# Reordering the opening of an eight-core attention and feed-forward kernel: transposes, projection units, slice loads and the rotation's table

## What was changed

The order of the first 24 units changes, and with it the lists of all engines. Tile 3 is transposed between step 7 and step 8 of unit 0; units 0 and 1 are now both values units; the warm-up matmuls ahead of unit 0 drop from 12 to 5. On VectorE the copy of tile 3 moves ahead of the statistics of tile 4, and the first rotation moves behind the statistics of tile 9. On GpSimd's queue the keys of head 1 are loaded behind tile 5 (before: tile 6), the queries of head 0 behind tile 7 (before: tile 8). SyncE loads the first part of the table when tile 9 has landed (before: tile 3), the second when head 1's queries have (before: tile 7), the third when tile 11 has (before: tile 10), the last when tile 15 has. The other moves on ScalarE follow the new order and are left out here.

```diff
@@ -102,10 +102,10 @@
 
 UNITS = []
 
-UNITS += [("V", 0, 0), ("K", 0, 0), ("V", 0, 1), ("K", 1, 0), ("V", 0, 2), ("Q", 0, 0)]
-UNITS += [("V", 0, 3), ("K", 0, 1), ("K", 1, 1), ("V", 0, 4), ("Q", 1, 1), ("Q", 0, 1)]
-UNITS += [("K", 1, 2), ("Q", 1, 2), ("V", 0, 5), ("Q", 0, 2), ("V", 0, 6), ("V", 0, 7)]
-UNITS += [("K", 0, 3), ("Q", 1, 3), ("Q", 1, 0), ("K", 0, 2), ("Q", 0, 3), ("K", 1, 3)]
+UNITS += [("V", 0, 0), ("V", 0, 1), ("K", 0, 0), ("K", 1, 0), ("V", 0, 2), ("Q", 0, 0)]
+UNITS += [("V", 0, 3), ("K", 0, 1), ("K", 1, 1), ("V", 0, 4), ("Q", 1, 0), ("Q", 0, 1)]
+UNITS += [("Q", 1, 1), ("V", 0, 5), ("K", 1, 2), ("Q", 1, 2), ("V", 0, 6), ("Q", 0, 2)]
+UNITS += [("V", 0, 7), ("K", 0, 3), ("Q", 1, 3), ("K", 0, 2), ("Q", 0, 3), ("K", 1, 3)]
 NSTART = len(UNITS)
 for g_ in range(1, NP):
     UNITS += [("V", g_, u) for u in range(8)]
@@ -408,32 +408,37 @@
                 transpose_tile(1)
                 keep_running(8)
                 transpose_tile(2)
-                keep_running(12)
-                units(0, 1)
+                keep_running(5)
+
+                for s in range(8):
+                    unit_step(0, s)
                 transpose_tile(3)
+                for s in range(8, 16):
+                    unit_step(0, s)
                 units(1, 2)
                 transpose_tile(4)
-                units(2, 3)
+                units(2, 4)
                 transpose_tile(5)
-                units(3, 5)
+                units(4, 5)
                 transpose_tile(6)
+                units(5, 6)
                 transpose_tile(7)
-                units(5, 7)
+                units(6, 7)
                 transpose_tile(8)
                 units(7, 8)
                 transpose_tile(9)
-                units(8, 10)
+                units(8, 11)
                 transpose_tile(10)
+                units(11, 12)
                 transpose_tile(11)
-                units(10, 12)
+                units(12, 13)
                 transpose_tile(12)
-                units(12, 13)
+                units(13, 14)
                 transpose_tile(13)
-                units(13, 14)
                 transpose_tile(14)
-                units(14, 15)
+                units(14, 16)
                 transpose_tile(15)
-                units(15, NSTART - 1)
+                units(16, NSTART - 1)
 
 
                 e.wait_ge(aT, NT)
@@ -620,8 +625,8 @@
                 rstd_of(3)
                 evac_first_half(2)
                 normalize(3)
+                evac_first_half(3)
                 evac_unit(0)
-                evac_first_half(3)
                 rstd_of(4)
                 normalize(4)
                 evac_unit(1)
@@ -629,50 +634,51 @@
                 rstd_of(5)
                 normalize(5)
                 evac_unit(2)
+                evac_unit(3)
+                evac_first_half(5)
                 rstd_of(6)
-                evac_first_half(5)
                 normalize(6)
-                evac_unit(3)
                 rstd_of(7)
+                evac_unit(4)
+                evac_first_half(6)
                 normalize(7)
...
@@ -867,40 +873,40 @@
                 stats(3)
                 evac_second_half(1)
                 evac_second_half(2)
+                evac_second_half(3)
                 stats(4)
-                evac_second_half(3)
                 stats(5)
                 evac_second_half(4)
                 stats(6)
-                rotate(1)
                 evac_second_half(5)
                 stats(7)
-                rotate(3)
                 evac_second_half(6)
                 stats(8)
                 evac_second_half(7)
                 stats(9)
+                rotate(2)
+                evac_second_half(8)
+                rotate(3)
                 rotate(5)
-                evac_second_half(8)
+                evac_second_half(9)
                 stats(10)
-                evac_second_half(9)
                 stats(11)
                 rotate(7)
                 stats(12)
                 evac_second_half(10)
+                stats(13)
                 evac_second_half(11)
-                stats(13)
                 stats(14)
+                evac_second_half(12)
                 stats(15)
-                evac_second_half(12)
                 rotate(8)
                 evac_second_half(13)
+                evac_second_half(14)
                 rotate(10)
                 rotate(11)
-                evac_second_half(14)
                 rotate(12)
                 evac_second_half(15)
-                for u in (13, 15, 18, 19, 20, 21, 22):
+                for u in (14, 15, 17, 19, 20, 21, 22):
                     rotate(u)
                 e.wait_ge(dC2, 3 * 16)
                 after_exp(0)
@@ -956,21 +962,33 @@
                     e.wait_ge(dXa[a % 4], 16 * (a // 4 + 1))
                     e.tensor_tensor(out=XA[a % 4][:, :], in0=XA[a % 4][:, :], in1=BS[cb % 2][:, :], op=ALU.add).then_inc(gB, 1)
 
-
-                for t in range(NT):
+                def load_x(t):
                     if t >= 4:
                         e.wait_ge(aN, t - 3)
                     e.dma_start(out=XS[t % 4][:, :], in_=bass.AP(x_d.tensor, t * 128 * E, [[E, 128], [1, E]])).then_inc(dX[t % 4], 16)
-                    if t == 3:
-                        load_wv(0)
-                    if t == 4:
-                        load_head(wk, wk_d, 0, dWk)
-                    if t == 6:
-                        load_head(wk, wk_d, 1, dWk)
-                    if t == 8:
-                        load_head(wq, wq_d, 0, dWq)
-                    if t == 9:
-                        load_head(wq, wq_d, 1, dWq)
+
+
+                load_x(0)
+                load_x(1)
+                load_x(2)
+                load_x(3)
+                load_wv(0)
+                load_x(4)
+                load_head(wk, wk_d, 0, dWk)
+                load_x(5)
+                load_head(wk, wk_d, 1, dWk)
+                load_x(6)
+                load_x(7)
+                load_head(wq, wq_d, 0, dWq)
+                load_x(8)
+                load_x(9)
+                load_head(wq, wq_d, 1, dWq)
+                load_x(10)
+                load_x(11)
+                load_x(12)
+                load_x(13)
+                load_x(14)
+                load_x(15)
                 for g in range(1, NP):
 
                     e.wait_ge(pU, last_unit_of_pair("V", g - 1) + 1)
@@ -1053,12 +1071,13 @@
                                 in_=bass.AP(tab_d.tensor, c * 1024, [[2 * S, 128], [1, 1024]])).then_inc(dTab[c], 16)
 
                 e.dma_start(out=idn[:, :], in_=idn_d).then_inc(dC, 16)
-                e.wait_ge(dX[3], 16)
+                e.wait_ge(dX[1], 48)
                 load_tab(0)
-                e.wait_ge(dX[3], 32)
+                e.wait_ge(dWq[1], 16)
                 load_tab(1)
-                e.wait_ge(dX[2], 48)
+                e.wait_ge(dX[3], 48)
                 load_tab(2)
+                e.wait_ge(dX[3], 64)
                 load_tab(3)
                 for cst, cst_d in ((tri, tri_d), (one, one_d), (onf, onf_d)):
                     e.dma_start(out=cst[:, :], in_=cst_d).then_inc(dC2, 16)
```

More of the change, by code:

```diff
@@ L631, in _ @@
                 evac_unit(2)
+                evac_unit(3)
+                evac_first_half(5)
                 rstd_of(6)
-                evac_first_half(5)
                 normalize(6)
-                evac_unit(3)
                 rstd_of(7)
+                evac_unit(4)
+                evac_first_half(6)
                 normalize(7)
-                evac_first_half(6)
-                evac_unit(4)
+                evac_unit(5)
                 evac_first_half(7)
@@ L642, in _ @@
                 normalize(8)
-                evac_unit(5)
                 rstd_of(9)
+                evac_unit(6)
+                evac_first_half(8)
                 normalize(9)
-                evac_first_half(8)
-                evac_unit(6)
                 evac_unit(7)
                 evac_first_half(9)
+                evac_unit(8)
                 rstd_of(10)
                 normalize(10)
-                evac_unit(8)
+                evac_unit(9)
                 rstd_of(11)
                 normalize(11)
-                evac_unit(9)
                 evac_first_half(10)
+                evac_unit(10)
+                rstd_of(12)
+                evac_unit(11)
+                normalize(12)
                 evac_first_half(11)
-                rstd_of(12)
-                normalize(12)
-                evac_unit(10)
                 rstd_of(13)
@@ L663, in _ @@
                 evac_first_half(12)
-                evac_unit(11)
                 rstd_of(14)
@@ L668, in _ @@
                 evac_unit(12)
+                evac_first_half(14)
+                evac_unit(13)
                 rstd_of(15)
                 normalize(15)
-                evac_first_half(14)
-                evac_unit(13)
                 evac_unit(14)
+                evac_unit(15)
                 evac_first_half(15)
```

(2 more changed lines are left out.)

## The program it belongs to

```python
xn = layernorm(x)                       # x: 8 x 2048 x 2048, one batch element a core
q, k, v = xn @ wq, xn @ wk, xn @ wv     # 16 heads of 128
q, k = apply_rope(q), apply_rope(k)
attn = softmax(q @ k^T / sqrt(128) + causal)
scale = mean(abs(weight))
w_t = clip(round(weight / (scale + 1e-10)), -1, 1) * scale
y = x + (attn @ v) @ wo + (xn @ w_t^T + bias)
```

## The kernel as it stood

| what | value |
|---|---|
| kernel, median of 3 | 1411.27 us |
| profiled execution | 1412.06 us |
| its span (slowest core, core 1) | 1410.5 us |
| PE busy | 1393.9 us (99%) |
| DVE busy | 786.8 us (56%) |
| ACT busy | 714.7 us (51%) |
| chain that ended last | PE 94%, DMA 3%, DVE 1% |
| PE busy from 24 to 64 us | 35.66 of 40 us, DMA share 1.01 |
| PE busy from 64 to 128 us | all of it |

### Its profile

The page is one execution under the profiler, slowest core; times in us unless marked ns, Lnnn a source line. Parts: engine busy times, 40 slices in busy tenths (PEclk is TensorE's granted clock), DMA queues, the critical chain, the costliest instruction groups (busy, mean ns, idle before and its releaser), DMA issues.

```text
span 1410.5 us, 24384 instructions; the slowest of 8 cores (1404.8 to 1410.5 us)
## 1 busy us (share of the span) xinstructions
PE 1393.9 (99%) x7830; PEld 750.3 (53%) x7830; DVE 786.8 (56%) x1302; ACT 714.7 (51%) x1011; POOL 117.4 (8%) x133
## 2 busy tenths in 40 slices
PE   7999999999999999999999999999999999999999
PEld 4665744744754664574475466444444444444444
DVE  4885477477679869869977975774501001001112
ACT  5763799789667768757757766773300000000000
POOL 1100000000000000000000000000012111131232
PEclk9999999999999999999999999999999999999999
DMA  9945453454143544434435310058373633545354
GB/s 248 274 140 91 95 129 97 104 137 114 46 111 78 113 90 98 91 87 99 100 84 105 92 30 16 16 171 221 95 245 105 134 127 90 116 113 115 94 153 134
DMA packets 56200, 162.16 MB, mean 115 GB/s; under 512 B 6160, under 2 KB 14736, under 8 KB 51984
## 3 DMA queue, kind: packets, MB, share of 16 engines
q1 hardware_dynamic: 35776, 83.80, 21.8%
q0 software_dynamic: 9360, 54.53, 19.6%
q10 hardware_dynamic: 10944, 22.29, 4.3%
HBM read 157.45 MB, written 36.70 MB: 138 GB/s over the span
## 4 chain that ended last, share of the span: by engine, by line
PE 94%; DMA 3%; DVE 1%; ACT 0%; issue 0%; DVEq 0%; SPq 0%; ACTq 0%; POOLq 0%
PE pj L340 31%; PE pj L330 15%; PE sc L515 7%; PE sc L473 6%; PE pj L515 4%; PE pv L515 4%; PE pv L473 3%; PE pj L473 3%; PE pv L388 3%; PE sc L365 3%; PE sc L364 3%; PE pv L389 3%; PE pj L320 3%; DMA xa<-x 2%; DMA xst<-x 2%; PE sc L357 1%
## 5 line engine op out<-in xcount | busy, mean ns | idle before, releaser
L598 ACT ACTIVATE et<-sc,bias 128x1024 bf16<-128x1024 f32 x320 | 313.7, 984 | 153.5 <-PE sc L365 95.3
L340 PE MATMUL pj<-xnT,wk_s 128*128 128x512 bf16 x1024 | 245.2, 381 | 3.3 <-DVE xnT L732 3.3
L330 PE MATMUL pj<-wv_s,xnT 128*128 128x256 bf16 x2048 | 244.3, 273 | 0.0
L340 PE MATMUL pj<-xnT,wq_s 128*128 128x512 bf16 x1024 | 242.5, 379 | 0.0
L330 PEld LDWEIGHTS pj<-wv_s,xnT 128*128 128x128 bf16 x2048 | 199.4, 98 | 43.4 <-issue 0.5
L749 DVE TENSOR_TENSOR tt<-rr,tab_s 128x1024 bf16<-128x1024 bf16 x128 | 156.4, 1222 | 38.7 <-ACT rr L573 36.9
L340 PEld LDWEIGHTS pj<-xnT,wk_s 128*128 128x128 bf16 x1024 | 99.4, 98 | 116.5 <-issue 5.8
L340 PEld LDWEIGHTS pj<-xnT,wq_s 128*128 128x128 bf16 x1024 | 99.2, 98 | 114.1
L769 DVE TENSOR_TENSOR acc<-acc,et 128x1024 f32<-128x1024 f32 x96 | 117.4, 1223 | 52.9 <-ACT et L598 51.0
L858 DVE TENSOR_TENSOR ob<-sc,xa 128x512 f32<-128x512 f32 x32 | 21.8, 690 | 185.8 <-PE sc L515 142.9
L957 POOL TENSOR_TENSOR xa<-xa,bs 128x512 f32<-128x512 f32 x64 | 80.6, 1262 | 356.8 <-DMA xa<-x 242.8
(11 more groups left out here) (115 smaller groups left out, 1575.6 us busy)
## 6 DMA issues: line engine op xcount, KB each, us to landing
wst<-wf SPq DMA_DIRECT2D x64, 512.0 KB, 5.3
xst<-x POOLq DMA_DIRECT2D x16, 1024.0 KB, 12.7
xa<-x SPq DMA_DIRECT2D x64, 256.0 KB, 5.1
y<-ob ACTq DMA_DIRECT2D x63, 256.0 KB, 4.8
wv_s<-wv POOLq DMA_DIRECT2D x8, 1024.0 KB, 9.5
wk_s<-wk POOLq DMA_DIRECT2D x16, 512.0 KB, 6.5
wq_s<-wq POOLq DMA_DIRECT2D x16, 512.0 KB, 5.9
wtT_scr<-qt SPq DMA_DIRECT2D x32, 256.0 KB, 2.9
```

What stands on the lines that cost most here:

```text
L330: mm = e.matmul(bank[:, (k // 16) * 256:(k // 16 + 1) * 256], cols(xnT, eb * S + tile * 128, 128, NT * S), cols(wv, eb * 256, 256, NT * 25 ...
L340: mm = e.matmul(bank[:, :], cols(w, (a % 2) * NT * 128 + s * 128, 128, NT * 256), cols(xnT, s * S + c * 512, 512, NT * S), start=(s == 0), ...
L598: e.activation(out=ET[x % NET][:, 0:n], in_=sc[:, 0:n], func=AF.Exp, scale=INV_SQRT_D, bias=bias3[:, :]).then_inc(aE, 1)
```

## Measured

The edit hardly moved the run time (+0.43%).

The changed kernel takes 1418.05 us against 1411.33 us: ratio 1.0043, 95% interval 1.0032 to 1.0055, so it is slower, by about 6 us. Medians in the text are over all executions; the ratios, their intervals and the medians in the table leave out those executions in which one die ran at a lower granted clock and took over 1% longer. Span of the profiled execution: 1418.4 us on core 2.

The account below looks back on a forecast made before the run. TensorE is held by tiles of x in the opening and hardly idle later, so a shift of the opening reaches the end nearly undiminished. The late table's 4.3 us on 1411.3 gives 1415.6 us, range 1409.5 to 1419.5.

Parts of the forecast that it names:

- a wait for the table would arise: VectorE reaches the first rotation at about 58 us and stands there until the table arrives at 62 to 66.
- 33 us between the table at 63.5 and the start of unit 14: Same work counted behind the table, one postponed rotation included; puts that start at 96 to 97 us, 4 to 5 later.
- TensorE would get ahead: In the opening, TensorE some 3 us ahead by tile 5, the 3.27 us wait before the first keys unit gone.
- this would be lost: The lead at tile 5 is lost in the 4 to 5 us later start, since TensorE waits there either way.
- the late table alone carries the loss: VectorE's wait at the first rotation holds the fifth values unit; about 1.5 us of slack afterwards; start 4 to 5 us later.
- the forecast 4.3 us: Net loss added to the kernel before, from the later start behind the table: 1411.3 + 4.3 = 1415.6 us.
- less competing traffic because the table comes later: Transfers in the opening meet less traffic; named with the estimate of TensorE some 3 us ahead by tile 5.

## Afterwards

### Why the prediction was right, and which terms were off

The main cause of the measured 0.43% (about 6 us): in the changed lists VectorE, which works strictly in order and on which TensorE depends through the statistics, the copies and the rotations, comes later to two points at which TensorE then waits. By the means of eight cores TensorE was 2.8 us ahead of the kernel before at the fourth values unit. It lost 4.7 us up to the fifth, 4.6 of them a wait for the copy of tile 9, which stood behind the late table and three rotations. It lost 4.5 more up to unit 14: 2.6 us of waits (2.1 of them stay when VectorE gets less work, for ScalarE then holds the same point), and 1.6 because the fifth values unit, at a lower clock behind its wait, took 5.3 us instead of 3.66. So the opening ends 6.4 us later, at 131.3 instead of 124.9. Behind it TensorE has no idle time to lose, and in all variants the kernel's time followed the end of the opening within 1.3 us. On VectorE's side: it stands idle 16.3 to 17.8 us on its way to the multiplication of unit 8, against 7.7 to 8.1 before, and that multiplication starts at 96.6 instead of 89.4 us (means).

- That a wait for the table would arise was right. The first part was forecast to arrive at 62 to 66 us; it came at 65.39 on the slowest core. VectorE waited there 3.9 to 6.3 us.
- The forecast put 33 us between the table at 63.5 and the start of unit 14, so at 96 to 97. It was 99.89 on the slowest core. The table came 1.9 us later than 63.5, and the stretch was 34.5 us: 33.2 to the start of the evacuation of unit 12 (at 98.61, released by the multiplication of unit 8), and 1.3 for that evacuation and the start behind it. (The profile puts that last wait down to a copy, but unit 14 needs only tiles 8 to 11, whose copies were done, and the bank that this evacuation frees at 99.21.) The transpose of tile 14 waited 1.5 us for ScalarE inside this stretch, which the forecast didn't count; here it lengthened nothing, since the evacuation came later.
- That TensorE would get ahead was right, and that this would be lost: the fourth values unit started 2.3 us earlier than before (55.58 against 57.92 on the slowest core of each), unit 14 7.9 us later (6.4 in the means).
- What the forecast had wrong is that the late table alone carries the loss. With the table put back to tile 3 and the rest changed, the kernel still takes 1417.29 us (ratio 1.0036, against 1.0043 with the late table, within the intervals), with the table at tile 7 1416.88. So the late table is the visible wait, but not the whole cause, and that the forecast 4.3 us came near the measured 6 is in part luck: the lists cost about 5 us also without the wait for which the 4.3 were counted.
- One thing that it didn't price is where the rotations stand when no table holds them. Its 33 us contain the one that was moved in behind the waiting rotation. But in the kernel before, the two early rotations ran while VectorE would have waited for transposes. Postponing them in the kernel before, with the statistics of tile 10 behind them, costs 0.49% (1419.40 us), as much as the whole change. For the changed order this isn't shown: moving one rotation forward there (table at tile 3) gave 1.4 us by the ratios, with intervals that overlap, and moving both gave a loss (1419.94 us).
- The gates stand in a row, and the clock falls behind the longer waits. At the end of the opening (means) the table put back to tile 3 gains 1.3 us, put back to tile 7 2.5, about 11 us less statistics on VectorE alone 1.7, the table at tile 3 and less statistics together 4.8, and that kernel takes 1414.95 us (ratio 1.0020). With the table back alone the wait of 4.6 us and the slow fifth values unit are gone, but the waits ahead of unit 14 grow from 2.6 to 3.7 us and unit 14 itself now runs slowly, 5.12 us instead of about 3.6. The same work taken off the kernel before gains nothing beyond the interval (0.9991). Together these say that VectorE's list is a limit in the changed kernel and not in the one before; by the kernel's times alone only the gain of the pair stands out (1.0007 to 1.0033 against 1.0032 to 1.0055).
- The forecast of "less competing traffic because the table comes later" was right and has its own worth: the statistics of tile 4 start at 29.0 to 29.8 us on all cores, with the table at tile 3 at 28.7 to 33.5. On the core where they started at 33.5 TensorE waited 5.08 us at tile 4 and then took 9.22 us for two units that take 7.07 elsewhere; it ended the opening last, at 134.4. The load at tile 7 had neither drawback in its one profiled execution (28.6 to 30.3, and no wait for the table).

The Trainium skill, "DMA: Bandwidth & Descriptors", section "Issuing engines are not separate DMA queues", says that transfers issued from different engines share the same 16 DMA engines. This case fits it: the table goes through SyncE's queue and tile 4 through GpSimd's, the DMA share is 0.96 to 1.04 between 20 and 70 us of the changed kernel, and an early table goes with a late tile 4 on some cores. The Trainium skill's "PSUM — Partial Sum Buffer", section "Engine vs sequencer instructions", calls VectorE's queue strictly first in, first out. The trace agrees: the copy of tile 9, whose transpose had ended at 64.5, ran at 72.66, behind the table's wait and the rotations.

Open: the rest. With the table at tile 3 and the lighter VectorE the changed order is still about 0.2% slower, and its opening ends 1.6 us late. The 2.1 us of waits at tile 14 and unit 14 cover that. They come with the new order of the units, in which tiles 13 and 14 are transposed back to back (before, a unit stood between them), while ScalarE works without a gap up to the normalization of tile 14. No run moved that transpose or ScalarE's list, so this is a reading of the trace and not a test. Between 42 and 64 us TensorE waits 1.9 to 2.2 us there for copies right ahead of values units (1.4 us before, at other places). Whether another placement of the rotations would suit the new order wasn't tried either.

### What to carry to other kernels

In the kernel before, short work on a helper engine stood where the engine would have waited anyway and cost nothing measurable; moved a few entries down its in-order list, which was packed there, it cost more than its duration. So compare when the helper reaches its last gate, not only the wait that a change removes; its idle time is a measure of that only between lists with the same work. When a wait is removed and the time stays, look for the next wait and for the clock behind it. And where a transfer is postponed to free bandwidth, compare the cores: its gain may lie only in the slowest ones, and its price on all.

### What the hardware showed that was not expected

Taking away a wait of 4.6 us moved the end of the opening by 1.3 to 2.5 us, since later waits grew and the clock fell behind them. A table part of 512 KB took 10.1 to 14.3 us to land while the DMA engines were full and 3.9 us for the last of its parts in the changed kernel (issued at 91.0, after the rush). TensorE's granted clock averaged 0.83 in the 10 us in which it had waited 5.57 us, and 0.77 in the 10 us behind two waits of 2.6 to 2.7 us in the run with the rotations postponed, where two units then took 9.15 us instead of 7.07: there two short waits cost as much clock as the long one. Waits of 1.50 and 1.18 us ahead of unit 14 left it at full speed in the changed kernel; waits of 2.54 and 1.06 us, with the table at tile 7, were followed by 0.50 between 95 and 100 us, and the unit took 6.50 us. Of the two levels, 1.2 and 2.4 GHz, the means between show a time at the lower one, and 0.50 is the lower one throughout.
